# The first mixture of experts: from every row through every expert to a sorted list of rows per expert

## The edit

During the attention each finished chunk is normalized again for the mixture, transposed and routed. A running count gives each token's place in the list of each of its two experts, and GpSimd writes the row and the number of its token there in HBM, 8 scatters of 128 rows per chunk. The lists are laid out one region per expert, and filled with zero rows and an index out of bounds first. After the attention a table says for 44 blocks (40 are computed) of 256 rows where each begins and which expert it takes. The mixture is a loop of 10 turns over 4 blocks: the block is fetched, transposed, and multiplied by weights that ScalarE and VectorE copy from a place read from the table; the output is scattered to HBM by choice and token. In the state space phase the two results of each token are read back, weighed by the softmax of the two logits and added by GpSimd, and VectorE takes the statistics there. The tables of the state space phase are laid out during the attention. The input's statistics are all taken in the first chunk, not one chunk ahead.

The core of the diff:

```diff
+                sp.wait_ge(s["region_cleared"], 16 * (c + 1))
+                sp.dma_start(all_regions[c], empty[:, 0:4 * ROW].unsqueeze(1).to_broadcast([P, EXPERTS, 4 * ROW])
+                             ).then_inc(s["region_cleared"], 16)
...
+            def rows_of(j):
+                act.wait_ge(s["sort"], at(j, SORT_STEPS, SHIFTED))
+                act.wait_ge(s["taken"], at(j, 3, 1))
+                for b in range(BATCH):
+                    last_row = act.activation(rows4(xr)[:, b, 0:D], xs[:, bass.ds(j * WIDE + b * P, P)], ACT.Identity,
+                                              bias=shift[:, b:b + 1], scale=gain[:, b:b + 1])
+                last_row.then_inc(s["sort_cols"], 1)
+            def sorted_columns(j):
+                act.wait_ge(s["sort_mm"], at(j, 3, 1))
+                act.activation(xrT[:, :], turn[:, :], ACT.Copy).then_inc(s["sort_cols"], 1)
...
+            def deviations(j):
+                pool.wait_ge(s["sort"], at(j, SORT_STEPS, DEVIATING))
+                pool.sem_inc(front.held, 1)
+                pool.tensor_tensor(of.rstd[:, bass.ds(j * BATCH, BATCH)], of.vpe[:, bass.ds(j * BATCH, BATCH)],
+                                   of.mhalf[:, 0:BATCH], ALU.pow).then_inc(s["powed"], 1)
+            def rows_kept(j, copies=sent_rows):
+                pool.wait_ge(s["sort_cols"], at(j, 2, 1))
+                pool.sem_inc(front.held, 1)
+                for k in range(2):
+                    pool.tensor_copy(rows4(copies[k])[:, :, 0:D], rows4(xr)[:, :, 0:D])
+                    pool.tensor_copy(rows4(copies[k])[:, :, D:ROW], ids[:, k * BATCH:(k + 1) * BATCH].unsqueeze(2)
+                                     ).then_inc(s["taken"], 1)
+                pool.wait_ge(s["taken"], at(j, 3, 3))
+                pool.sem_inc(front.held, 1)
+                pool.tensor_scalar(ids[:, :], ids[:, :], float(P), None, ALU.add).then_inc(s["taken"], 1)
+            def sent_off(j, which, copies=sent_rows, slots=slot):
+                pool.wait_ge(s["put"], at(j, PLACED, PLACED))
+                pool.wait_ge(s["region_cleared"], at(j, 16, 32))
+                pool.sem_inc(front.held, 1)
+                for n in which:
+                    k, b = divmod(n, BATCH)
+                    pool.indirect_dma_start(sorted_rows, bass.IndirectOffsetOnAxis(slots[:, n:n + 1], 0),
+                                            copies[k][:, b * ROW:(b + 1) * ROW], None,
+                                            bounds_check=EXPERTS * REGION - 1, oob_is_err=False).then_inc(s["sorted"], 16)
+            def landed(j):
+                pool.wait_ge(s["sorted"], at(j, NSORTED, NSORTED))
+                pool.sem_inc(s["sent"], 1)
...
+            def step(i, p, last=False, sorts=True, sends=True, lands=True):
+                if p == 1 and sorts:
+                    deviations(i - 1)
                 if not (last and p >= PAIRS - AHEAD_PAIRS):
                     decayed_queries(*target(i, p))
+                if p == 1 and sends:
+                    rows_kept(i - 2)
+                if p == 2 and sends:
+                    sent_off(i - 2, range(0, 3))
+                if p == 3 and sends:
+                    sent_off(i - 2, range(3, 6))
+                if p == 0 and lands:
+                    sent_off(i - 3, range(6, 8))
+                    landed(i - 3)
...
+            sent_off(LAST - 2, range(6, 8))
+            landed(LAST - 2)
+            rows_kept(LAST - 1)
+            deviations(LAST)
+            sent_off(LAST - 1, range(8))
+            rows_kept(LAST, [kT[:, k * 2 * WIDE:(k + 1) * 2 * WIDE] for k in range(2)])
+            sent_off(LAST, range(8), [kT[:, k * 2 * WIDE:(k + 1) * 2 * WIDE] for k in range(2)], last_slot)
+            pool.wait_ge(s["sorted"], NSORTED * CHUNKS)
...
+            def rows_turned(j):
+                pe.wait_ge(s["sort_cols"], at(j, 2, 1))
+                for b in range(BATCH):
+                    mm = pe.transpose(turn[:, b * P:(b + 1) * P], xr[:, b * ROW:b * ROW + D], ident[:, :])
+                mm.then_inc(s["sort_mm"], 1)
+            def logits_of(j, bank=stp, cols=LG):
+                pe.wait_ge(s["sort_cols"], at(j, 2, 2))
+                for b in range(BATCH):
+                    mm = pe.matmul(bank[:, cols.start + b * EXPERTS:cols.start + (b + 1) * EXPERTS],
+                                   xrT[:, b * P:(b + 1) * P], router[:, :], start=True, stop=True)
+                mm.then_inc(s["sort_mm"], 1)
+            def counted(j, bank=stp, within=WITHIN, totals=TOTALS):
+                pe.wait_ge(s["sort"], at(j, SORT_STEPS, CHOSEN))
+                pe.matmul(bank[:, within], before[:, :], either[:, :], start=True, stop=True)
+                pe.matmul(bank[:, totals], ones[:, :], either[:, :], start=True, stop=True).then_inc(s["sort_mm"], 1)
...
+            counted(LAST - 1, proj[0])
+            pe.wait_ge(s["yT"], at(LAST, 4, PAIRS + 1))
+            rows_turned(LAST)
+            logits_of(LAST, proj[1])
+            pe.wait_ge(s["put"], at(LAST - 1, PLACED, SUMS_READ))
+            counted(LAST, proj[0])
...
+            def shifts(j):
+                tiles = bass.ds(j * BATCH, BATCH)
+                dve.wait_ge(s["powed"], at(j, 1, 1))
+                dve.sem_inc(front.held, 1)
+                dve.tensor_copy(gain[:, :], of.rstd[:, tiles]).then_inc(s["sort"], 1)
+                dve.scalar_tensor_tensor(shift[:, :], of.mean[:, tiles], -1.0, of.rstd[:, tiles], ALU.mult, ALU.mult
+                                         ).then_inc(s["sort"], 1)
...
+            def largest(j, n, values, best, mask):
+                dve.tensor_reduce(best[:, :], by_token(values), AX.X, ALU.max).then_inc(s["sort"], 1)
+                after(j, n + 1)
+                dve.tensor_tensor(by_expert(eq), by_expert(values), spread(best), ALU.is_equal).then_inc(s["sort"], 1)
+                after(j, n + 2)
+                dve.tensor_tensor(by_expert(eq), by_expert(eq), RK, ALU.mult).then_inc(s["sort"], 1)
+                after(j, n + 3)
+                dve.tensor_reduce(top[:, :], by_token(eq), AX.X, ALU.max).then_inc(s["sort"], 1)
+                after(j, n + 4)
+                dve.tensor_tensor(by_expert(mask), by_expert(eq), spread(top), ALU.is_equal).then_inc(s["sort"], 1)
+                after(j, n + 5)
+            def logits_read(j, bank=stp, cols=LG):
+                dve.wait_ge(s["sort_mm"], at(j, 3, 2))
+                dve.sem_inc(front.held, 1)
+                dve.tensor_copy(by_expert(logits), bank[:, cols].rearrange("p (b e) -> p e b", b=BATCH)).then_inc(s["sort"], 1)
+            def chosen(j):
+                after(j, LOGITS_READ)
+                largest(j, LOGITS_READ, logits, best, first_mask)
+                dve.scalar_tensor_tensor(rest[:, :], first_mask[:, :], -BIG, logits[:, :], ALU.mult, ALU.add
+                                         ).then_inc(s["sort"], 1)
+                after(j, LOGITS_READ + 6)
+                largest(j, LOGITS_READ + 6, rest, next_best, second_mask)
+                dve.tensor_tensor(either[:, :], first_mask[:, :], second_mask[:, :], ALU.add).then_inc(s["sort"], 1)
+                dve.tensor_tensor(sorting.apart[:, bass.ds(j * BATCH, BATCH)], next_best[:, :], best[:, :], ALU.subtract
+                                  ).then_inc(s["sort"], 1)
+            def placed(j, bank=stp, slots=slot):
+                def after_put(n):
+                    dve.wait_ge(s["put"], at(j, PLACED, n))
+                    dve.sem_inc(front.held, 1)
+                dve.wait_ge(s["sort_mm"], at(j, 3, 3))
+                dve.sem_inc(front.held, 1)
+                dve.tensor_tensor_scan(incl[:, :], restart[:, :], bank[:, TOTALS], 0.0, ALU.mult, ALU.add).then_inc(s["put"], 1)
+                after_put(1)
+                dve.tensor_tensor(pos[:, :], incl[:, :], bank[:, TOTALS], ALU.subtract).then_inc(s["put"], 1)
+                after_put(2)
+                dve.tensor_tensor(pos[:, :], pos[:, :], bank[:, WITHIN], ALU.add).then_inc(s["put"], 1)
+                after_put(3)
+                dve.tensor_tensor(by_expert(pos), by_expert(pos),
+                                  sorting.place[:, :].unsqueeze(2).to_broadcast([P, EXPERTS, BATCH]), ALU.add
+                                  ).then_inc(s["put"], 1)
+                after_put(4)
+                dve.tensor_tensor(sorting.place[:, :], sorting.place[:, :], by_expert(incl)[:, :, BATCH - 1], ALU.add
+                                  ).then_inc(s["put"], 1)
+                dve.tensor_tensor(rest[:, :], pos[:, :], first_mask[:, :], ALU.mult).then_inc(s["put"], 1)
+                dve.tensor_tensor(eq[:, :], pos[:, :], second_mask[:, :], ALU.mult).then_inc(s["put"], 1)
+                after_put(7)
+                dve.tensor_reduce(slot_f[:, 0:BATCH], by_token(rest), AX.X, ALU.add).then_inc(s["put"], 1)
+                dve.tensor_reduce(slot_f[:, BATCH:], by_token(eq), AX.X, ALU.add).then_inc(s["put"], 1)
+                if slots is slot:
```

(188 more changed lines are left out.)

569 lines of the change are left out of this document (282 added, 287 removed).

## The program it belongs to

```python
x = x + attention(layernorm(x))        # 8 heads, decayed linear attention, gated
x = x + mixture(layernorm(x))          # below; 8 experts, top 2
x = x + state_space(layernorm(x))
x = x + routed_mixture(layernorm(x))   # 8 experts with a capacity, top 2

def mixture(tokens):                   # 4096 tokens
    logits = tokens @ router_w.T
    topv, topi = top_k(logits, 2)
    w = softmax(topv)
    gate = zeros((T, 8)).at[arange(T)[:, None], topi].add(w)
    out = 0
    for e in range(8):
        h = gelu(tokens @ w1[e].T)     # 128 -> 256
        y = h @ w2[e].T                # 256 -> 128
        out = out + gate[:, e:e + 1] * y
    return out
```

## Where the time went without the edit

| what | value |
|---|---|
| median of 3 runs | 1075.77 us (1075.53 to 1078.33) |
| the profiled execution | 1076.09 us, its span 1074.3 us |
| TensorE busy over the span | 93% |
| VectorE, ScalarE, GpSimd busy over the span | 51%, 42%, 29% |
| 50 to 440 us: TensorE, VectorE, ScalarE, GpSimd busy | 383.37, 210.51, 153.16, 73.36 us of 390 |
| first and last start of the mixture's hidden product | 341.5 and 573.0 us |
| last start of VectorE's addition to `xs` in the mixture | 578.5 us |
| GpSimd, 128x512 times a table (L288), 32 times | 1704 ns each |
| GpSimd, 128x512 plus a bias (L1471) | 1272 ns each |
| granted TensorE clock, mean | 0.977 of full speed |

### Profiler output for the unedited kernel

How to read it: one execution, slowest core, us unless ns; L and a number is a source line. 1 busy time by engine, 2 the same in 40 slices (tenths; PEclk the granted TensorE clock), 3 DMA queues, 4 the chain that set the end, 5 groups by cost and what they waited for, 6 DMA issues and landing times. The chain is left out here.

```text
span 1074.3 us, 24091 instructions
## 1 busy us (share of the span) xinstructions
PE 997.1 (93%) x9444; PEld 820.0 (76%) x9444; DVE 545.0 (51%) x1595; ACT 456.1 (42%) x937; POOL 310.2 (29%) x306
## 2 busy tenths in 40 slices
PE   4999999999997999999998899999996999999990
PEld 2787887887885777777776668999985578999990
DVE  4555555565454555555543777546366733222225
ACT  5544444344431333333334866633332544444441
POOL 2221211222111111111111000013703176777765
PEclk9999999999998999999999999999996999999995
DMA  7900000000000000000000002000005013322235
GB/s 246 372 1 0 0 0 0 0 0 0 1 2 1 1 1 1 1 1 1 1 1 1 3 3 23 2 4 4 1 2 199 6 55 88 87 84 92 84 101 157
DMA packets 45064, 43.61 MB, mean 41 GB/s; under 512 B 10788, under 2 KB 39077, under 8 KB 44465
## 3 DMA queue, kind: packets, MB, share of 16 engines
q1 hardware_dynamic: 38496, 32.46, 9.8%
q0 software_dynamic: 4608, 8.37, 2.2%
q10 hardware_dynamic: 1872, 1.58, 0.5%
HBM read 22.41 MB, written 21.09 MB: 40 GB/s over the span
## 5 line engine op out<-in xcount | busy, mean ns | idle before, releaser
L672 PEld LDWEIGHTS moe_outp<-mixture_W,moe_hT 128*128 128x128 f32 x1024 | 124.2, 192 | 30.1 <-issue 30.1
L709 ACT ACTIVATE moe_hT<-moe_hid 128x512 f32<-128x512 f32 x128 | 76.4, 597 | 141.6 <-PE moe_hid L662 141.6
L772 DVE SCALAR_TENSOR_TENSOR xs<-moe_outp,moe_gates,xs 128x128 f32<-128x128 f32 x256 | 72.0, 344 | 107.7 <-PE moe_outp L672 107.7
L672 PE MATMUL moe_outp<-mixture_W,moe_hT 128*128 128x128 f32 x1024 | 124.5, 275 | 0.0
L662 PE MATMUL moe_hid<-moe_XT,mixture_W 128*128 128x512 f32 x256 | 123.2, 605 | 0.0
L288 POOL TENSOR_TENSOR attn_qd<-attn_qT,attn_qpow 128x512 f32<-128x512 f32 x32 | 54.5, 1704 | 206.1 <-DVE attn_qT L484 205.6
L1126 ACT ACTIVATE routed_hT<-routed_hid,routed_B 128x256 f32<-128x256 f32 x160 | 65.6, 470 | 81.2 <-PE routed_hid L1049 81.1
L968 POOL DMA_INDIRECT results<-routed_outs,routed_target x80 | 83.2, 1040 | 29.7 <-issue 15.5
L1061 PE MATMUL routed_outp<-routed_W,routed_hT 128*128 128x128 f32 x640 | 77.8, 275 | 0.0
L953 POOL DMA_INDIRECT queue_in<-routed_XN,routed_slot x64 | 64.0, 1000 | 45.8 <-DVE routed_slot L1221 22.4
L1049 PE MATMUL routed_hid<-routed_cols,routed_W 128*128 128x256 f32 x320 | 75.8, 380 | 0.5 <-DVE routed_cols L1269 0.5
(11 more groups left out here) (257 smaller groups left out, 1981.4 us busy)
## 6 DMA issues: line engine op xcount, KB each, us to landing
queue_in<-attn_empty SPq DMA_DIRECT2D x8, 645.0 KB, 8.0
routed_rows<-queue_in SPq DMA_DIRECT2D x40, 129.0 KB, 2.2
results<-attn_zero SPq DMA_DIRECT2D x8, 512.0 KB, 8.4
routed_W<-m1w SPq DMA_DIRECT2D x2, 2048.0 KB, 10.2
xs<-x SPq DMA_DIRECT2D x8, 256.0 KB, 4.5
mixture_W<-m0w SPq DMA_DIRECT2D x2, 1024.0 KB, 6.7
routed_XN<-results SPq DMA_DIRECT2D x8, 256.0 KB
routed_XT<-results SPq DMA_DIRECT2D x8, 256.0 KB, 4.0
```

Of the source, the lines that this page charges most:

```text
L672: mm = pe.matmul(outp[n % 3][:, b * P:(b + 1) * P], hT[n % 2][:, m * WIDE + b * P:m * WIDE + (b + 1) * P], W2[:, (e * HB + m) * P:(e * HB ...
L709: act.activation(hT[n % 2][:, m * WIDE:(m + 1) * WIDE], hid[(n * HB + m) % 3][:, :], act_fn).then_inc(s["act"], 1)
L772: last = dve.scalar_tensor_tensor(xb, outp[n % 3][:, b * P:(b + 1) * P], gates[i % 2][:, b * EXPERTS + e:b * EXPERTS + e + 1], xb, ALU.mul ...
```

## A guess before measuring

The prediction took TensorE to bound the kernel in the attention (98% busy) and the first mixture. Its terms: 1076 - 104 (mixture) + 27 (attention) + 22 (between phases) + 8 (state space) = 1029 us, range 992 to 1062 us.

## Timing with the edit

Faster: a run takes 2.5% less time than it did.

The kernel takes 1049.67 us (median of 8 runs, 1047.46 to 1050.62) against 1076.44 us before (8 runs); the ratio is 0.9749, 95% interval 0.9738 to 0.9759. Faster, by 26.8 us; 47 us were forecast.

The account below looks back on a forecast made before the run.

Parts of the forecast that it names:

- The mixture: First mixture: 40 blocks of 256 rows at 3.1 us each replace 64 expert steps; 237 us falls to some 133, minus 104.
- The attention: Attention: added transposes, logits and count products, some 2.9 us, and perhaps 1 us of stalls per chunk, 7 chunks: plus 27 us.
- Between the phases: After the attention's last addition: chain to the places some 14 us, last eight scatters and landing 13 us; net plus 22.
- The step that failed: State space phase: GpSimd weighs and adds results, VectorE takes statistics; most hides behind TensorE and VectorE, plus 8 us.

## Looking back

### Why the prediction was right on the side and 21 us too low

The forecast was 1029 us, in a range of 992 to 1062 us; measured were 1049.67 us against 1076.44 us, a gain of 26.8 us where 47 were forecast.

**The main cause of the gain.** The mixture runs 40 blocks of 256 rows instead of 64 passes over 512 rows. From its first hidden product to the first squaring of the state space phase it takes 117.0 us instead of 238.4: 121.4 us less. Of these, 94.4 us are given back: 26.9 in the attention, 37.6 between its last combining product (the one that makes a chunk's attention output) and the mixture's first product, 27.2 in the squarings of the state space phase (from the first to the last) and 2.7 behind them. That leaves the 27 us of gain.

**The mixture: mechanism right, size 17 us too careful.** A block was forecast at 3.1 us: GpSimd's two scatters, 2.6 us, as the least, and 0.5 us more for register loads, loop ends and copies. It took 2.44 us. In the loop the two scatters alone set the pace, GpSimd starting one every 1.275 us; the rest hid behind them. With one scatter per block instead of two the time from first to last hidden product fell from 97.5 to 85.6 us and the kernel by 21.6 us, to 1028.06 us.

**The attention: right in size, not in its parts.** Forecast were 27 us, 2.9 us of products and 1 us of stalls for each of 7 chunks, 20 and 7 us; measured 26.9 us, of which 16.0 are TensorE's work and 10.9 are waiting, mostly for VectorE, which has the sorting in its order. That the sum fits is luck. The products were forecast too dear mainly because the row that gave the four logits products 1.88 us was taken at a granted clock of 0.50, at the start of the old mixture; in the attention, at a clock of 1.00, they took 0.97 us per chunk. GpSimd's scatters had no part in it: without all 64 of them the last combining product started at the same time.

**Between the phases: 15.6 us more than forecast.** Forecast were 22 us more than before, measured 37.6; of that, 4.8 us are the fetch and transpose of the first block, which the forecast counted in the mixture. Divided as in the forecast, the mixture gave 12.6 us more than forecast and the way between the phases took 10.8 us more. From the last addition to the last places it took 19.9 us, not 14. The chain there advances by 0.34 us per small VectorE operation, where the routing in the old mixture advanced by 0.22 us. The last eight scatters took 10.0 us and the next phase worked only 8.1 us behind them, 18.1 us where 13 were forecast. With the scatters of the attention left out, 1.2 us passed from VectorE's last operation to the next phase, and the mixture began 12.5 us earlier.

These three together were forecast as minus 55 us and measured as minus 56.9: their errors cancel.

**The step that failed.** In the state space phase GpSimd weighs and adds the results, four operations for each of 8 chunks, and VectorE takes the statistics. The forecast said of this work: "most hides behind TensorE and VectorE, I count plus 8". It was plus 29.9 us, 27.2 of them in the squarings and 2.7 behind. These 21.9 us too few are about the whole of what the forecast missed by. The forecast names no wait and no step in which this work would stand in front of something that TensorE needs. Leaving out one thing after another, the squarings came back from 99.8 us to the 72.6 us of before. TensorE runs the same 1344 instructions in each row:

| left out or put back, each on top of the last | squarings | difference | TensorE busy | granted clock |
|---|---|---|---|---|
| kernel after | 99.8 us | | 77.2 us | 0.86 |
| GpSimd's four operations per chunk | 89.7 us | -10.1 | 71.8 us | 0.92 |
| VectorE's statistics, GpSimd's powers of each chunk and the waits for them | 82.7 us | -7.0 | 67.7 us | 0.98 |
| the old order of steps, input product two behind the transposes | 73.8 us | -8.9 | 67.3 us | 0.97 |
| TensorE kept busy in the pause before | 72.6 us | -1.2 | 65.7 us | 1.00 |

The shares hold for this order of removal, and each is read from one execution; with the stage left as it is, two other executions had 98.9 and 100.1 us.

What the four operations cost is hardly a wait for their sum: when the same operations ran with nobody waiting for them, the squarings took 98.4 us. What the runs show beside them is contention. VectorE's convolution step with two SBUF operands takes 0.74 us without them (740 to 751 ns, 48 times) and up to 1.75 us beside them, and of GpSimd's own operations the multiplications by a weight stretch from 1.04 to 1.48 us:

```profile
563.67 1.48 POOL L1782 TENSOR_TENSOR ssm_turn_buf<-ssm_turn_buf,sorting_w_b 128x512 f32<-128x512 f32 x1
564.18 1.52 DVE L2170 SCALAR_TENSOR_TENSOR ssm_big_b<-ssm_big_a,powers_CW,ssm_big_b 128x512 f32<-128x512 f32 x1
...
571.26 1.41 DVE L2170 SCALAR_TENSOR_TENSOR ssm_big_b<-ssm_big_a,powers_CW,ssm_big_b 128x512 f32<-128x512 f32 x2
```

The last line is two steps in 1.41 us, the pace without contention. Over the squarings the same 195 instructions keep VectorE busy for 73.6 us with the operations and for 61.4 us without.

By the Trainium skill, "SBUF — State Buffer", section "Who interferes with whom", a VectorE instruction with two SBUF inputs contends with a GpSimd instruction that reads SBUF, and one with a single input outside the two-port modes does not. The trace agrees for the large instructions: the copies from PSUM in the same stage take 435 ns on average with the operations and 439 ns without them, and the convolution steps 861 and 743 ns. The small statistics operations take 0.15 to 0.17 us as a rule, but single ones with two inputs took up to 1.2 us beside GpSimd's; in the run in which nobody waited, two with a single SBUF input did so as well, once each (1.12 and 1.24 us).

The lower granted clock is part of the loss. TensorE took 77.2 us for the same instructions instead of 65.7, 11.5 of the 27.2 us; 5.4 of these went with the four operations and 4.1 with the statistics and powers. It fell in a stage in which TensorE had come to wait. No run kept it up with the operations in place, so contention, the later powers and the clock are not priced apart within the 10.1 us.

The order of steps is mostly a matter of distance. A chunk's rows are transposed on TensorE, ScalarE copies the columns out, and TensorE multiplies them, in steps between the squarings. Brought one step closer to the transposes, the input product waits 13.6 us for ScalarE's columns instead of 5.7 us, 7.9 of the 8.9 us. Starting later and using fewer steps per chunk did not show in the squarings: spread over four steps each but at the same distance, they took 91.5 us, against 90.7 us. It shows behind them: the spread alone took the way to the next product from 45.0 to 42.5 us, which is the 2.7 us given back there.

The pause ahead of the squarings costs by the granted clock. With all the above left out or put back, it was 0.61 of full speed over the 17 us in which TensorE did nothing, and 0.85 in the 13 us after, between the levels of 1.2 and 2.4 GHz; with products that nobody reads in the pause it was 1.00 in both, and the squarings took 1.2 us less. That is in line with the Trainium skill, "TensorE: Matmul & The Clock Gate", part 1, by which the throttled state is the default and activity releases it.

### What to carry to other kernels

Work that moves off one engine arrives in another's order: for each stage that receives it, look at which copy or product stands behind it in that order and at whether both engines read two SBUF operands at once, and do not take the free share of busy time as room. Where TensorE comes to wait, look at its granted clock too: the same instructions took 77.2 us here in place of 65.7. And read a product's cost only from a row at the clock at which it will run. When a loop is closed tighter, keep the distance between a producer on one engine and its consumer on another; one step less cost at least as much here as all statistics (7.9 us of waiting against 7.0 us). A loop whose results leave by row scatters is priced first by the scatters, here 1.275 us per 128 rows and 8 us behind the last.

### What the hardware showed that was not expected

- After a phase that ends in scatters from GpSimd, 8.1 us pass from the end of the last one to the next phase's work, with data landing or with all rows out of bounds. With one scatter per block, spaced out, it was 4.8 us (498.2 to 503.0 us), and with no scatters in the phase 1.2 us. Of this, 2.3 us are their landing; the rest stays open.
- A scatter whose 128 rows are all out of bounds costs GpSimd as much as one that writes: 972 ns in both, and the mixture took 117.1 us in place of 117.0.
- Register loads from a table in SBUF on three engines did not show in the loop: a block took 2.14 us when the scatters allowed it.
- TensorE's granted clock fell below full speed inside a stage of many short waits: it was 0.86 on average in the squarings and 0.68 from 535 to 550 us, where the longest single waits of TensorE in the stage were 4.2 and 3.6 us. Before, it was 1.00 in all of the stage.
- In the loop ScalarE loads its function table once in each of the 10 turns, 1.28 us each, 12.8 us in all, off the path:

```profile
L1078 ACT ACT_TABLE_LOAD x10 | 12.8, 1283 | 17.2 <-PE moe_hid L1040 17.2
```
